# The block form of v moved from ScalarE's copies to DMAs inside SBUF in a small-field attention kernel

## The chip, the cores and the metric

The kernel runs on all 8 cores of one Trainium2 chip. The cores work on separate slices of the batch and exchange nothing. The metric is the device time of one launch in microseconds, which the slowest core sets. The time before is 158.26 us, the median of 3 runs (156.57 to 161.02).

## The reference

Self-attention among the 40 fields of each of 2048 samples, with 4 heads of 32 and 64 inputs per field, all in float32:

```python
def _L0_rec_ref(x, Wq, bq, Wk, bk, Wv, bv, Wr, br):
    B, F, E = x.shape                       # 2048, 40, 64
    H, D = (HEADS, ATT)                     # 4, 32
    q = (jnp.einsum('bfe,oe->bfo', x, Wq) + bq).reshape(B, F, H, D)
    k = (jnp.einsum('bfe,oe->bfo', x, Wk) + bk).reshape(B, F, H, D)
    v = (jnp.einsum('bfe,oe->bfo', x, Wv) + bv).reshape(B, F, H, D)
    scale = 1.0 / jnp.sqrt(jnp.float32(E))
    att = jnp.einsum('bfhd,bghd->bhfg', q, k) * scale
    att = jax.nn.softmax(att, axis=-1)
    out = jnp.einsum('bhfg,bghd->bfhd', att, v).reshape(B, F, H * D)
    res = jnp.einsum('bfe,oe->bfo', x, Wr) + br
    return jax.nn.relu(out + res)
```

## The kernel before

A core has 256 samples and takes them 8 at a time, in 32 steps. The 8 samples of a step form 4 pairs; the two samples of a pair are its two sides, and side `s` lies in partitions 64*s to 64*s+39 of what has fields in the partitions. All of x (5.2 MB a core) has room in SBUF (`x_raw`), so it is loaded without waiting for anything.

The program has no scheduler. Each engine has its own list of instructions, written out in a loop over groups n = 0 to 36, and semaphores join them. A group mixes stages of several steps: the queries and keys of step n, the scores of step n-1 (`LAG_SCORES`), the shift by the maxima of step n-2, the attention of step n-3 (`LAG_ATTEND`), the sum with the residual of step n-4 and the store of step n-5 (`LAG_STORE`).

- SP (from L177): loads the biases, the weights and x in six chunks of 1, 1, 2, 4, 8 and 16 steps (`chunks_of`, L42), all issued at the start; then, for each step, it waits for `y_ready` and stores y by two DMAs of 40 rows, one a side (L192).
- DVE: rounds x to its high part (`high_part`, L359), copies the keys out of PSUM (`kT`, L394), takes the maxima (L398 to L413) and normalises (`normalise`, L418 and L424).
- POOL: the low part of x (L203), the diagonal blocks of the maxima (`m_diag`, L214), the sum with the residual (`y_sum`, L223), and at the start the memsets of `x_high`, `x_low` and `v_bd`.
- PE, in a group: queries and keys (L456 into `o_bank`), 64 small matmuls for the scores (L500 into `s_buf`), 32 for the attention (L544 into `o_bank`), two for the shift (L523), then eight for values and residual (L456 into `vr_bank`).
- ACT, in a group: the copy of the queries (`qT`, L263), then v and the residual out of `vr_bank` (`values_and_residual`, L273 and L278), a swap of maxima (`m_swap`, L289), two exponentials (`pT`, L297) and the relu (`y_rows`, L305).

The attention of a head multiplies the exponentials of two samples at once: their keys lie below each other in the 128 partitions, so v stands in a block form, `v_bd`, with the member m = 0 of a stack in partitions 0 to 63 and columns of its own, m = 1 in partitions 64 to 127, and zeros elsewhere. A 33rd column per head holds ones and gives the sum of the exponentials. The values come out of PSUM by side, not by member, so ACT fills a step's `v_bd` by four copies of 64 partitions, one for each side and member:

```python
for side in range(SIDES):
    for m in range(MEMBERS):
        nc.scalar.copy(v_bd[HALF * m:HALF * (m + 1), n % VB, side::SIDES, :, m, 0:DIM],
                       vr_bank[HALF * side:HALF * (side + 1), m::MEMBERS, 0:OUT]...)
```

`v_bd` has 3 buffers (`VB`); each is cleared once by POOL (L243), and ACT writes its column of ones once (L330). `vr_bank` has one buffer: PE's `values_and_residual(n)` waits until ACT has read that of step n-1 (`v_ready`, `r_ready`). Ahead of the first step PE runs eleven matmuls on zeros (L553).

Of the kernel before, what the change touches and what calls it, by code (L numbers as in the profile page):

```python
# [12 lines left out]
CORES = 8  # L13
# [14 lines left out]
VW = DIM + 1  # L28
# [7 lines left out]

C_PICK, C_REAL, C_MEMBER, C_ALL = 0, QUAD, QUAD + 1, QUAD + 1 + MEMBERS

XB, VB, RB, YB = 4, 3, 4, 4


def chunks_of(steps):  # L42

    sizes, left = [], steps
    while left:
        size = min(left, max(1, sum(sizes)))
        sizes.append(size)
        left -= size
    return sizes


def attention_kernel(nc, xT_in, w_in, bias_in, const_in, out):
# [5 lines left out]
    with ExitStack() as ctx:  # L58
# [6 lines left out]
        def sem(name):  # L65
            return ctx.enter_context(nc.semaphore(name))
# [18 lines left out]
        qT = sb("qT", [P, 2, TOK])  # L85
        v_bd = sb("v_bd", [P, VB, STACKS, HEADS, MEMBERS, VW])
        res = sb("res", [P, RB, PAIRS * OUT])
# [25 lines left out]
        v_cleared = sem("v_cleared")  # L113
        sums_set = sem("sums_set")
        bias_made = sem("bias_made")
# [14 lines left out]
        r_ready = sem("r_ready")  # L130
        v_ready = sem("v_ready")
        m_parted = sem("m_parted")
        m_swapped = sem("m_swapped")
# [15 lines left out]
        GROUPS = STEPS + LAG_STORE  # L149
        V_PARTS = SIDES * MEMBERS  # L150

        LAST = STEPS - 1
# [23 lines left out]
        @block.sync  # L176
        def _(sp):  # L177
            def load(c):
                steps = slice(FIRST[c], FIRST[c] + CHUNKS[c])
                sp.dma_start(x_raw[:, steps], xT_in[:, steps]).then_inc(x_loaded[c], 16)  # L180

            sp.dma_start(bias_raw[HALF:P], bias_in.to_broadcast([HALF, W_ALL + OUT])).then_inc(bias_loaded, 16)
            sp.dma_start(w_raw[:], w_in).then_inc(w_loaded, 16)
            load(0)
            sp.dma_start(consts[:], const_in).then_inc(const_loaded, 16)
            for c in range(1, len(CHUNKS)):
                load(c)
            for n in range(STEPS):

                sp.wait_ge(y_ready, n + 1)  # L190
                for side in range(SIDES):
                    sp.dma_start(out[n, side], y_rows[HALF * side:HALF * side + FIELDS, n % YB]).then_inc(y_stored[n % YB], 16)  # L192
            for buf in range(YB):

                sp.wait_ge(y_stored[buf], 16 * SIDES * (STEPS // YB))

        @block.gpsimd
        def _(pool):
# [28 lines left out]
            for buf in range(XB):  # L227
# [6 lines left out]
                pool.wait_ge(x_cleared, X_CLEARED * (buf + 1) + 1)  # L234

            pool.wait_ge(bias_made, 2)
            pool.wait_ge(cleared, 2)
# [3 lines left out]
            for buf in range(VB):  # L241

                pool.memset(v_bd[:, buf].rearrange("k a h m v -> k (a h m v)"), 0.0).then_inc(v_cleared, 1)  # L243
                if buf == 0:
                    low_part(1)
# [10 lines left out]
        def _(act):  # L256
# [42 lines left out]
            def relu(n):  # L299
                if n >= YB:  # L300

                    act.wait_ge(y_stored[n % YB], 16 * SIDES * (n // YB))
                if n < LAST:
# [13 lines left out]
            for n in range(GROUPS):  # L317
# [3 lines left out]
                if exists(n):  # L321
                    queries(n)
                if n < VB:
                    if n == 0:
                        act.wait_ge(const_loaded, 16)
                    act.wait_ge(v_cleared, n + 1)
                    for m in range(MEMBERS):

                        rows = slice(HALF * m, HALF * (m + 1))
                        nc.scalar.copy(v_bd[rows, n, :, :, m, DIM],  # L330
                                       consts[rows, C_REAL:C_REAL + 1].unsqueeze(2).to_broadcast([HALF, STACKS, HEADS])).then_inc(sums_set, 1)
                if n - LAG_SCORES == LAST:
# [121 lines left out]
        def _(pe):  # L454
# [53 lines left out]
            def values_and_residual(n):  # L508
                if n >= 1:

                    pe.wait_ge(v_ready, V_PARTS * n)
                    pe.wait_ge(r_ready, n)
# [15 lines left out]
            def attend(n):  # L528
                pe.wait_ge(v_ready, V_PARTS * (n + 1))
                pe.wait_ge(p_ready, 2 * (n + 1))  # L530
                for j in range(STACKS // SIDES):
# [8 lines left out]
                    for h in range(HEADS):  # L540
                        for side in range(SIDES):
# [16 lines left out]
            for n in range(GROUPS):  # L558
# [12 lines left out]
                if n == LAG_SHIFT:  # L571
                    pe.wait_ge(picks_ready, 2 + MEMBERS)
                if n == LAG_ATTEND:
                    pe.wait_ge(sums_set, MEMBERS * VB)
                if exists(n - LAG_ATTEND):
# [42 lines left out]
```

## Time and profile before

| | us |
|---|---|
| median of 3 runs (lowest, highest) | 158.26 (156.57, 161.02) |
| the profiled execution, its own time | 158.51 |
| span of its slowest core (core 0) | 156.7 |
| spans of the 8 cores | 153.7 to 156.7 |
| busy in core 0: PE, ACT, POOL, DVE | 139.4 (89%), 132.1 (84%), 117.1 (75%), 112.5 (72%) |

A span reaches from a core's first to its last instruction; the time of a launch has something around it. PE is the matmul stream, PEld the weight loads beside it. Matmuls are pipelined, so a busy share of PE is not its peak. In waits and chain, "issue" is time in which an engine waited for nothing that the profile shows. The granted clock is a share of TensorE's full speed, whose two levels are 1.2 and 2.4 GHz.

### The profile page before, as it was taken

Reading aid. Unit: us, or ns where it says so; the run is one execution under the profiler, and the core shown is the slowest. Engines: PE = TensorE matmul, PEld = TensorE weight load, DVE = VectorE, ACT = ScalarE, POOL = GpSimd, SP = SyncE. Lnnn points to the kernel's source line nnn. Section 1 sums busy time; section 2 is a strip of 40 time slices with the busy share of each in tenths; the row PEclk is TensorE's granted clock in tenths of the full one; section 3 lists DMA queues with packets and bytes.
Section 4 is the critical chain, followed back from the end, with each engine's and each line's share of the span. In section 5 each row is a group of like instructions: output and inputs, shape, how many; then the busy total and the mean of one; then the engine's idle time right before and its main releaser. Section 6 shows DMA issues by size and latency. Waiting matters only on the chain.

```text
span 156.7 us, 8536 instructions; the slowest of 8 cores (153.7 to 156.7 us)
## 1 busy us (share of the span) xinstructions
PE 139.4 (89%) x3531; PEld 115.9 (74%) x3531; DVE 112.5 (72%) x368; ACT 132.1 (84%) x363; POOL 117.1 (75%) x119
## 2 busy tenths in 40 slices
PE   7489739999999999999999999999999999997850
PEld 2187629888888888888888888888788888885740
DVE  4776616777777777777877777777777778776762
ACT  3438842899999999999999999999989999998681
POOL 7774642688888888888887888888877888856760
PEclk9968996999999999999999999999999999999999
DMA  1899940001110111110111111111111111111123
GB/s 63 221 286 332 350 198 9 6 6 42 48 46 25 66 45 48 41 48 30 36 34 42 46 46 46 48 46 44 46 46 46 40 39 35 33 42 46 48 90 121
DMA packets 4471, 11.48 MB, mean 73 GB/s; under 512 B 912, under 2 KB 1168, under 8 KB 4176
## 3 DMA queue, kind: packets, MB, share of 16 engines
q1 hardware_dynamic: 4432, 10.93, 21.2%
q8 instruction: 28, 0.46, 1.3%
q14 instruction: 11, 0.09, 0.2%
HBM read 5.69 MB, written 5.24 MB: 70 GB/s over the span
## 4 chain that ended last, share of the span: by engine, by line
PE 79%; issue 6%; DVE 4%; POOL 3%; DMA 2%; ACT 2%; POOLq 1%; SPq 0%; DVEq 0%
PE vr_bank L456 21%; PE o_bank L544 20%; PE s_buf L500 19%; PE o_bank L456 11%; PE s_buf L523 8%; DMA w_raw<-w_in 2%; POOL m_diag L214 2%; POOL y_sum L223 1%; DVE y_att L424 1%; POOLq L58 1%; ACT v_bd L273 1%; DVE w_high L368 1%; DVE s_buf L398 1%; DVE y_sum L432 1%; DVE w_first L372 0%
## 5 line engine op out<-in xcount | busy, mean ns | idle before, releaser
L214 POOL TENSOR_TENSOR m_diag<-m_split,ident 128x640 bf16<-128x640 bf16 x32 | 43.9, 1373 | 28.6 <-DVE m_split L413 28.6
L273 ACT COPY v_bd<-vr_bank 64x256 f32<-64x256 f32 x128 | 47.7, 372 | 3.6 <-PE vr_bank L456 1.2
L398 DVE TRANSPOSE_TENSOR_REDUCE s_buf<-s_buf 128x20 f32<-128x640 f32 x32 | 27.7, 865 | 20.6 <-PE s_buf L500 20.6
L223 POOL TENSOR_TENSOR y_sum<-res,y_att 128x512 f32<-128x512 f32 x31 | 39.6, 1279 | 2.6 <-DVE y_att L424 0.5
L500 PE MATMUL s_buf<-qT,kT 32*40 32x40 f32 x2048 | 33.4, 206 | 6.3 <-issue 2.5
L544 PE MATMUL o_bank<-v_bd,pT 128*40 128x66 f32 x1024 | 37.5, 226 | 1.6 <-ACT pT L297 0.8
L500 PEld LDWEIGHTS s_buf<-qT,kT 32*40 32x40 f32 x2048 | 25.7, 116 | 16.6 <-issue 8.5
L456 PE MATMUL vr_bank<-w_first,x_high 128*128 128x256 f32 x128 | 35.3, 307 | 0.9 <-ACT res L278 0.9
L544 PEld LDWEIGHTS o_bank<-v_bd,pT 128*40 128x40 f32 x1024 | 32.1, 119 | 4.0 <-issue 1.5
L456 PE MATMUL vr_bank<-w_second,x_low 128*128 128x256 f32 x128 | 32.6, 287 | 0.0
L424 DVE TENSOR_TENSOR y_att<-o_bank,r_sum 128x256 f32<-128x256 f32 x64 | 27.2, 425 | 4.3
L456 PEld LDWEIGHTS vr_bank<-w_first,x_high 128*128 128x128 f32 x128 | 24.9, 194 | 5.2 <-issue 4.0
L203 POOL TENSOR_TENSOR x_low<-x_raw,x_high 64x320 fp32r<-64x320 f32 x31 | 26.6, 859 | 2.2 <-DVE x_high L359 2.1
L297 ACT ACTIVATE pT<-s_buf 128x320 f32<-128x320 f32 x64 | 24.5, 435 | 2.5 <-PE s_buf L523 1.8
L456 PEld LDWEIGHTS vr_bank<-w_second,x_low 128*128 128x128 f32 x128 | 25.0, 195 | 0.0
L456 PE MATMUL o_bank<-x_high,w_first 128*128 128x320 f32 x64 | 19.9, 318 | 2.3 <-DVE w_first L372 2.3
L456 PE MATMUL o_bank<-x_low,w_second 128*128 128x320 f32 x64 | 19.7, 316 | 0.1
L305 ACT ACTIVATE y_rows<-y_sum 128x512 f32<-128x512 f32 x31 | 19.5, 633 | 0.2
L394 DVE COPY kT<-o_bank 128x320 f32<-128x320 f32 x32 | 15.7, 492 | 5.4 <-PE o_bank L456 3.3
L278 ACT COPY res<-vr_bank 128x512 f32<-128x512 f32 x32 | 18.7, 586 | 0.8
L263 ACT COPY qT<-o_bank 128x320 f32<-128x320 f32 x32 | 13.6, 425 | 3.6 <-PE o_bank L456 3.5
L289 ACT COPY m_swap<-s_buf 32x20 f32<-32x20 f32 x64 | 10.7, 167 | 5.9 <-DVE s_buf L398 4.4
(43 smaller groups left out, 120.0 us busy)
## 6 DMA issues: line engine op xcount, KB each, us to landing
y<-y_rows SPq DMA_DIRECT2D x64, 80.0 KB
x_raw<-xT_in SPq DMA_DIRECT2D x1, 2560.0 KB, 20.3
x_raw<-xT_in SPq DMA_DIRECT2D x1, 1280.0 KB, 12.3
x_raw<-xT_in SPq DMA_DIRECT2D x1, 640.0 KB, 7.8
x_raw<-xT_in SPq DMA_DIRECT2D x2, 160.0 KB, 4.5
x_raw<-xT_in SPq DMA_DIRECT2D x1, 320.0 KB, 6.7
w_raw<-w_in SPq DMA_DIRECT2D x1, 256.0 KB, 3.9
bias_raw<-bias_in SPq DMA_DIRECT2D x1, 160.0 KB, 3.0
```

What stands on the lines that cost most here:

```text
L203: pool.tensor_tensor(tokens(x_low[0:HALF, n % XB]), by_pair(x_raw[0:HALF, n]), tokens(x_high[0:HALF, n % XB]), ALU.subtract).then_inc(x_re ...
L214: pool.tensor_tensor(m_diag[:], m_split[:, n % 2].unsqueeze(2).to_broadcast([P, BLOCKS, QUAD]), ident[:].unsqueeze(1).to_broadcast([P, BLO ...
L223: pool.tensor_tensor(y_sum[:, n % 3], res[:, n % RB], y_att[:, n % 2], ALU.add).then_inc(sum_ready, 1)
L273: nc.scalar.copy(v_bd[HALF * m:HALF * (m + 1), n % VB, side::SIDES, :, m, 0:DIM], vr_bank[HALF * side:HALF * (side + 1), m::MEMBERS, 0:OUT ...
L278: nc.scalar.copy(res[:, n % RB].rearrange("f (i c) -> f i c", c=OUT), vr_bank[:, :, OUT:2 * OUT]).then_inc(r_ready, 1)
L297: nc.scalar.activation(pT[:, n % 2, j], s_buf[n % 2][:, j, 0:TOK], ACT.Exp, scale=SCALE).then_inc(p_ready, 1)
L305: nc.scalar.activation(y_rows[:, n % YB], y_sum[:, n % 3], ACT.Relu).then_inc(y_ready, 1)
L398: nc.vector.tensor_reduce(m_part[n % 2].rearrange("k (t b) -> k t b", t=2), s_buf[n % 2][:, :, 0:TOK].rearrange("k t (b c) -> k t b c", c= ...
L424: nc.vector.tensor_tensor(y_att[:, n % 2, half(j)].rearrange("r (a d) -> r a d", d=DIM), o_part[:, j, :, 0:DIM], r_sum[:, j].unsqueeze(2). ...
L456: return nc.tensor.matmul(to, lhs, rhs, start=(part == 0), stop=(part == 1), skip_group_check=True)
L500: mm = nc.tensor.matmul(s_buf[n % 2][HALF * m:HALF * m + FIELDS, t, at:at + FIELDS], kT[rows, n % 2, FIELDS * b:FIELDS * (b + 1)], qT[rows ...
L544: mm = nc.tensor.matmul(o_bank[HALF * side:HALF * side + FIELDS, j, 0:8 * VW].rearrange("f (m h v) -> f m h v", m=MEMBERS, h=HEADS)[:, :, ...
```

## The change

ACT copies v out of PSUM as it stands, by one copy of 128 partitions, into a new buffer `v_rows` [128, 3, member, 2, head, 33], whose column of ones POOL sets once for all. SP then fills `v_bd` by four DMAs inside SBUF, each of 64 partitions with one run of 264 elements (1056 bytes): side s, member m of `v_rows` goes to the partitions of member m in `v_bd`. The dimensions of `v_bd` are put in the order member, side, stack, head, so that both ends of such a move are whole runs; PE's attention now reads a head as two runs of 33 elements. PE waits for the moves (`v_moved`) where it waited for ACT's copies, and for `vr_bank` it still waits for ACT. The ones of ACT (L330) are gone with their wait in PE.

y is stored with all 128 rows by one DMA a step (256 KB, 24 unused rows a side among them; 160 KB in two before), and the host drops the unused rows. Of x only steps 0 to 7 are loaded at the start (1, 1, 2 and 4 steps); steps 8 to 31 go in loads of two steps, each issued six groups ahead of its first step. The program of SP becomes a loop over the groups.

```diff
+EARLY, AHEAD = 8, 6
+V_MOVED = 4 * 16
@@ chunks_of
-        size = min(left, max(1, sum(sizes)))
+        size = min(left, max(1, sum(sizes)) if sum(sizes) < EARLY else 2)
@@ buffers
-        v_bd = sb("v_bd", [P, VB, STACKS, HEADS, MEMBERS, VW])
+        v_rows = sb("v_rows", [P, VB, MEMBERS, STACKS // SIDES, HEADS, VW])
+        v_bd = sb("v_bd", [P, VB, MEMBERS, SIDES, STACKS // SIDES, HEADS, VW])
@@ sync
             for c in range(1, len(CHUNKS)):
-                load(c)
-            for n in range(STEPS):
+                if FIRST[c] < EARLY:
+                    load(c)
+
+            def spread_values(n):
+                if n >= VB:
+
+                    sp.wait_ge(o_made, 2 * (n - VB + 1))
+                else:
+                    sp.wait_ge(v_cleared, n + 1)
+                sp.wait_ge(v_ready, n + 1)
+                for m in range(MEMBERS):
+                    for side in range(SIDES):
+                        sp.dma_start(v_bd[HALF * m:HALF * (m + 1), n % VB, m, side], v_rows[HALF * side:HALF * (side + 1), n % VB, m]).then_inc(v_moved[n % VB], 16)
+
+            def store(n):
                 sp.wait_ge(y_ready, n + 1)
-                for side in range(SIDES):
-                    sp.dma_start(out[n, side], y_rows[HALF * side:HALF * side + FIELDS, n % YB]).then_inc(y_stored[n % YB], 16)
+                sp.dma_start(out[n], y_rows[:, n % YB]).then_inc(y_stored[n % YB], 16)
+
+            for n in range(GROUPS):
+                if exists(n - LAG_SCORES):
+                    spread_values(n - LAG_SCORES)
+                if n + AHEAD in FIRST and n + AHEAD >= EARLY:
+                    sp.wait_ge(q_ready, n + 1)
+                    load(FIRST.index(n + AHEAD))
+                if exists(n - LAG_STORE):
+                    store(n - LAG_STORE)
@@ gpsimd
+            pool.memset(v_rows[:].rearrange("k b m j h v -> k (b m j h) v")[:, :, DIM:VW], 1.0).then_inc(ones_set, 1)
+            pool.wait_ge(ones_set, 1)
@@ scalar, values_and_residual
                 if n >= VB:
-                    act.wait_ge(o_made, 2 * (n - VB + 1))
-                for side in range(SIDES):
-                    for m in range(MEMBERS):
-
-                        nc.scalar.copy(v_bd[HALF * m:HALF * (m + 1), n % VB, side::SIDES, :, m, 0:DIM],
-                                       vr_bank[HALF * side:HALF * (side + 1), m::MEMBERS, 0:OUT].rearrange("k j (h d) -> k j h d", d=DIM)).then_inc(v_ready, 1)
+                    act.wait_ge(v_moved[n % VB], V_MOVED * (n // VB))
+                else:
+                    act.wait_ge(ones_set, 1)
+                nc.scalar.copy(v_rows[:, n % VB, :, :, :, 0:DIM].rearrange("k m j h d -> k j m h d"),
+                               vr_bank[:, :, 0:OUT].rearrange("k (j m) (h d) -> k j m h d", m=MEMBERS, d=DIM)).then_inc(v_ready, 1)
@@ tensor, attend
-                pe.wait_ge(v_ready, V_PARTS * (n + 1))
+                pe.wait_ge(v_moved[n % VB], V_MOVED * (n // VB + 1))
...
-                                                  v_bd[:, n % VB, SIDES * j + side, h],
+                                                  v_bd[:, n % VB, :, side, j, h],
```

On ACT one step in the middle of the program reads so before:

```order
L263 COPY qT<-o_bank 128x320
L273 COPY v_bd<-vr_bank 64x2x4x32 x4
L278 COPY res<-vr_bank 128x512
L289 COPY m_swap<-s_buf 32x20 x2
L297 ACTIVATE pT<-s_buf 128x320 x2
L305 ACTIVATE y_rows<-y_sum 128x512
```

and so with the change:

```order
L288 COPY qT<-o_bank 128x320
L297 COPY v_rows<-vr_bank 128x2x2x4x32
L302 COPY res<-vr_bank 128x512
L313 COPY m_swap<-s_buf 32x20 x2
L321 ACTIVATE pT<-s_buf 128x320 x2
L329 ACTIVATE y_rows<-y_sum 128x512
```

Four copies of v became one; the rest of ACT's order is the same.

SP from its third load of x on, before (with what each instruction waits for):

```order
L180 DMA x_raw<-xT_in 128x320
L180 DMA x_raw<-xT_in 128x640
L180 DMA x_raw<-xT_in 128x1280
L180 DMA x_raw<-xT_in 128x2560
L180 DMA x_raw<-xT_in 128x5120
L192 DMA y<-y_rows 40x512 [waits y_ready]
L192 DMA y<-y_rows 40x512
L192 DMA y<-y_rows 40x512 [waits y_ready]
L192 DMA y<-y_rows 40x512
```

and with the change, from the load of steps 4 to 7 on:

```order
L183 DMA x_raw<-xT_in 128x1280
L202 DMA v_bd<-v_rows 64x264 [waits v_ready,v_cleared]
L202 DMA v_bd<-v_rows 64x264 x3
L202 DMA v_bd<-v_rows 64x264 [waits v_ready,v_cleared]
L202 DMA v_bd<-v_rows 64x264 x3
L183 DMA x_raw<-xT_in 128x640 [waits q_ready]
L202 DMA v_bd<-v_rows 64x264 [waits v_ready,v_cleared]
L202 DMA v_bd<-v_rows 64x264 x3
L202 DMA v_bd<-v_rows 64x264 [waits v_ready,o_made]
L202 DMA v_bd<-v_rows 64x264 x3
L183 DMA x_raw<-xT_in 128x640 [waits q_ready]
L202 DMA v_bd<-v_rows 64x264 [waits v_ready,o_made]
```

The two large loads left the start; four moves of v a step (the first with the wait, three behind it) and the loads of two steps stand between the stores.

PE at the attention of step 0 and the shift behind it, before:

```order
L544 MATMUL o_bank<-v_bd,pT 40x2x33 [waits p_ready,q_ready,v_ready,sums_set]
L544 MATMUL o_bank<-v_bd,pT 40x2x33 x7
L544 MATMUL o_bank<-v_bd,pT 40x2x33 [waits k_ready,q_ready]
L544 MATMUL o_bank<-v_bd,pT 40x2x33 x7
L523 MATMUL s_buf<-m_diag,pick 104x320 [waits diag_ready]
L523 MATMUL s_buf<-m_diag,pick 104x320
```

and with the change:

```order
L559 MATMUL o_bank<-v_bd,pT 40x2x33 [waits q_ready,p_ready,v_moved0]
L559 MATMUL o_bank<-v_bd,pT 40x2x33 x7
L559 MATMUL o_bank<-v_bd,pT 40x2x33 [waits k_ready,q_ready]
L559 MATMUL o_bank<-v_bd,pT 40x2x33 x7
L538 MATMUL s_buf<-m_diag,pick 104x320 [waits diag_ready]
L538 MATMUL s_buf<-m_diag,pick 104x320
```

Nothing moved on PE. The attention waits for the DMAs of v (`v_moved0`) in place of ACT's copies.

## Rows read from the trace of the kernel before

**Rows 1.** Cores: span and mean granted TensorE clock of two cores

```profile
core 0: 156.7 us, clock 0.976
...
core 6: 154.5 us, clock 0.970
```

**Rows 2.** Windows, core 0: us, PE, PEld, DVE, ACT, POOL busy, clock, DMA, GB/s

```profile
16.00:20.00 4.00, 2.92 (x72) 2.42 (x60) 2.60 (x8) 3.55 (x12) 2.77 (x3) 1.00 1.04 364
20.00:24.00 4.00, 1.51 (x50) 1.34 (x51) 0.82 (x1) 1.52 (x4) 1.16 (x2) 0.87 0.43 167
24.00:28.00 4.00, 4.00 (x66) 3.52 (x62) 2.51 (x11) 1.75 (x6) 1.52 (x2) 0.71 0.00 0
40.30:61.10 20.80, 20.36 (x568) 17.41 (x560) 16.18 (x56) 19.91 (x56) 17.44 (x16) 1.00 0.13 43
```

**Rows 3.** Timeline of PE, core 0: start us, us, in brackets idle before

```profile
18.29 0.42 PE L456 MATMUL o_bank<-x_high,w_first 128*128 128x320 f32 x1
...
22.59 0.54 PE L500 MATMUL s_buf<-qT,kT 32*40 32x40 f32 x31 [2.49 <-issue]
...
26.86 0.30 PE L456 MATMUL o_bank<-x_high,w_first 128*128 128x320 f32 x1
```

**Rows 4.** Waits (us in total, times, longest): core 6, 12 to 28; core 0, start

```profile
PE vr_bank L456 <- ACT res L278: 1.5, 2, 0.7
...
PEld s_buf L500 <- issue: 0.6, 3, 0.2
...
PE vr_bank L456 <- ACT res L278: 0.9, 1, 0.9
```

**Rows 5.** Timeline of one step, core 0: start us, us, engine, line, operation

```profile
100.31 0.59 ACT L278 COPY res<-vr_bank 128x512 f32<-128x512 f32 x1
...
100.67 0.48 PE L523 MATMUL s_buf<-m_diag,pick 128*104 128x320 bf16 x2
...
101.01 0.19 PEld L456 LDWEIGHTS vr_bank<-w_first,x_high 128*128 128x128 f32 x1 [0.17 <-issue]
...
102.87 1.57 ACT L273 COPY v_bd<-vr_bank 64x256 f32<-64x256 f32 x4
...
103.78 1.01 PE L544 MATMUL o_bank<-v_bd,pT 128*40 128x66 f32 x28
```

**Rows 6.** Timeline of a step in which ACT was early, core 0

```profile
41.78 0.58 ACT L278 COPY res<-vr_bank 128x512 f32<-128x512 f32 x1
...
42.33 0.48 PE L523 MATMUL s_buf<-m_diag,pick 128*104 128x320 bf16 x2
42.53 0.39 PE L456 MATMUL vr_bank<-w_first,x_high 128*128 128x256 f32 x1
```

**Rows 7.** Groups of the page: busy us, mean ns of one, idle before

```profile
L273 ACT COPY v_bd<-vr_bank 64x256 f32<-64x256 f32 x128 | 47.7, 372 | 3.6 <-PE vr_bank L456 1.2
...
L278 ACT COPY res<-vr_bank 128x512 f32<-128x512 f32 x32 | 18.7, 586 | 0.8
```

**Rows 8.** DMA issues: KB each, median us to landing

```profile
x_raw<-xT_in SPq DMA_DIRECT2D x2, 160.0 KB, 4.5
...
w_raw<-w_in SPq DMA_DIRECT2D x1, 256.0 KB, 3.9
```

**Rows 9.** Timeline of SP: start us, us of issuing and waiting

```profile
1.36 0.58 SPq L183 DMA_DIRECT2D w_raw<-w_in  x1
1.99 0.42 SPq L180 DMA_DIRECT2D x_raw<-xT_in  x1
...
2.92 2.63 SPq L180 DMA_DIRECT2D x_raw<-xT_in  x5
...
151.84 2.92 SPq L192 DMA_DIRECT2D y<-y_rows  x6
```

**Rows 10.** Timeline of the tail, core 0

```profile
147.24 1.55 ACT L273 COPY v_bd<-vr_bank 64x256 f32<-64x256 f32 x4
...
150.66 1.00 PEld L544 LDWEIGHTS o_bank<-v_bd,pT 128*40 128x40 f32 x32 [1.10 <-issue]
```

More of the change, by code:

```diff
@@ L34 @@
 BIAS_HIGH, BIAS_LOW = HALF, HALF + QUAD
-C_PICK, C_REAL, C_MEMBER, C_ALL = 0, QUAD, QUAD + 1, QUAD + 1 + MEMBERS
+C_PICK, C_MEMBER, C_ALL = 0, QUAD, QUAD + MEMBERS
 XB, VB, RB, YB = 4, 3, 4, 4
+EARLY, AHEAD = 8, 6
+V_MOVED = 4 * 16
 def chunks_of(steps):
@@ L113, in attention_kernel @@
         v_cleared = sem("v_cleared")
-        sums_set = sem("sums_set")
+        ones_set = sem("ones_set")
         bias_made = sem("bias_made")
@@ L131, in attention_kernel @@
         v_ready = sem("v_ready")
+        v_moved = [sem(f"v_moved{i}") for i in range(VB)]
         m_parted = sem("m_parted")
@@ L149, in attention_kernel @@
         GROUPS = STEPS + LAG_STORE
-        V_PARTS = SIDES * MEMBERS
         LAST = STEPS - 1
@@ L186, in _ @@
             for c in range(1, len(CHUNKS)):
-                load(c)
-            for n in range(STEPS):
-                sp.wait_ge(y_ready, n + 1)
-                for side in range(SIDES):
-                    sp.dma_start(out[n, side], y_rows[HALF * side:HALF * side + FIELDS, n % YB]).then_inc(y_stored[n % YB], 16)
+                if FIRST[c] < EARLY:
[10 more added lines that the diff above has]
+            def store(n):
+                sp.wait_ge(y_ready, n + 1)
+                sp.dma_start(out[n], y_rows[:, n % YB]).then_inc(y_stored[n % YB], 16)
[7 more added lines that the diff above has]
+                    store(n - LAG_STORE)
             for buf in range(YB):
-                sp.wait_ge(y_stored[buf], 16 * SIDES * (STEPS // YB))
+                sp.wait_ge(y_stored[buf], 16 * (STEPS // YB))
         @block.gpsimd
@@ L241, in _ @@
             for buf in range(VB):
-                pool.memset(v_bd[:, buf].rearrange("k a h m v -> k (a h m v)"), 0.0).then_inc(v_cleared, 1)
+                pool.memset(v_bd[:, buf].rearrange("k m s j h v -> k (m s j h v)"), 0.0).then_inc(v_cleared, 1)
                 if buf == 0:
@@ L300, in relu @@
                 if n >= YB:
-                    act.wait_ge(y_stored[n % YB], 16 * SIDES * (n // YB))
+                    act.wait_ge(y_stored[n % YB], 16 * (n // YB))
                 if n < LAST:
@@ L322, in _ @@
                     queries(n)
[L323 to L331, printed above, removed]
                 if n - LAG_SCORES == LAST:
@@ L509, in values_and_residual @@
                 if n >= 1:
-                    pe.wait_ge(v_ready, V_PARTS * n)
+                    pe.wait_ge(v_ready, n)
                     pe.wait_ge(r_ready, n)
@@ L572, in _ @@
                     pe.wait_ge(picks_ready, 2 + MEMBERS)
-                if n == LAG_ATTEND:
-                    pe.wait_ge(sums_set, MEMBERS * VB)
                 if exists(n - LAG_ATTEND):
@@ L600 @@
         consts[p, C_PICK + p % QUAD] = -1.0
-        consts[p, C_REAL] = 1.0 if p % HALF < FIELDS else 0.0
         consts[p, C_MEMBER + p // HALF] = 1.0
@@ L612 @@
             for name, a in per_core[0].items()]
-    args.append(nc.dram_tensor("y", (steps, SIDES, FIELDS, PAIRS * OUT), _mybir.dt.float32, kind="ExternalOutput").ap())
+    args.append(nc.dram_tensor("y", (steps, SIDES * HALF, PAIRS * OUT), _mybir.dt.float32, kind="ExternalOutput").ap())
     attention_kernel(nc, *args)
     r = run_bass_kernel_spmd(nc, per_core, core_ids=list(range(CORES)))
-    rows = np.stack([result["y"] for result in r.results]).reshape(CORES * steps, SIDES, FIELDS, PAIRS, OUT)
+    rows = np.stack([result["y"] for result in r.results]).reshape(CORES * steps, SIDES, HALF, PAIRS, OUT)[:, :, :FIELDS]
     return np.ascontiguousarray(rows.transpose(0, 3, 1, 2, 4)).reshape(batch, FIELDS, OUT)
```

## The prediction

> **What bounds the kernel now.** The cores come first [rows 1]: the slowest span is 156.7 us (core 0), yet core 6 needs 154.5 for the same program, so a core can lose something that is not work. The profiled execution took 158.51 us, 1.8 more than its slowest span, beside the median of 158.26. Sums are made on spans, and 1.8 is added at the end.
>
> The windows [rows 2] split the span. From 40 to 61 us PE and ACT are both nearly full: 20.36 and 19.91 of 20.8 us for 5 steps, 4.16 us a step; DVE has 16.2, POOL 17.4. Before that core 0 has a hole: PE does 1.51 us of work from 20 to 24, and in 24 to 28 its granted clock is 0.71, which mixes the two levels. The DMA share is 1.04 until 20 and 0.43 in 20 to 24, so the hole comes while the big loads of x run out.
>
> The timeline of PE names it [rows 3]: 2.49 us of idle time before 22.59, amid the scores of step 2, put down to "issue". No engine is waited for; PE's instructions aren't there. The projections of one step and of the next start at 18.29 and 26.86, 8.57 us apart where a step takes 4.16: 4.4 us lost, the stall itself and the work at the lower clock behind it. The waits differ by core [rows 4]: in core 6 no "issue" before the scores is longer than 0.2 us.
>
> Which of PE and ACT paces a step? The chain lists only PE, because a wait below its resolution is merged into the work. The timeline of one step [rows 5] decides. The copy of `res` ends at 100.90, the first weight load for `vr_bank` starts 0.11 behind it, at 101.01, and that is 0.34 behind the shift (100.67). Where ACT was early [rows 6], `res` ended at 42.36, beside the shift (42.33), and the `vr_bank` matmul started 0.20 behind the shift. So PE waits about 0.15 us in each step for ACT's copy of `res`. The loop closes: from the end of `res` to the next copy of v 1.97 (PE's matmuls and `qT`), 1.60 for four copies of v, 0.59 for `res`: 4.16. Without ACT in it PE alone would need 4.16 - 0.15 = 4.01.
>
> **The change part by part.** *ACT.* Four copies of 64x256 (372 ns each, 1.60 us with their gaps) become one of 128x512. The nearest row is `res`, the same shape out of the same bank: 586 ns [rows 7]. The runs of 32 in the destination are as before. ACT gets 1.0 us a step back, but the step gets only PE's wait, since PE is next; POOL and DVE have over 0.6 us of room. There are some 27 steady steps: 27 x 0.15 = **-4.0**. Bounds: 0, if another wait stands right behind; and 27 x 0.25 = -6.7, if half of PE's idle time left in [rows 2] went too, 0.1 a step.
>
> *Startup.* In core 6 PE waits 1.5 us in two places for `res`, in core 0 0.9 in one [rows 4]. ACT's copies are 1.0 shorter ahead of each, and the six copies of ones are gone from ACT, so the waits go: **-1.5** and **-0.9**. POOL's new memset is 48 elements a row, long before PE takes what follows it: nothing.
>
> *Loads.* Steps 8 to 31, 3.9 MB, no longer queue at the start; 1.3 MB of x stay. At the 364 GB/s of [rows 2] the queue is empty near 8 us, 12 us before the missing instructions are wanted. In the middle, at a DMA share of 0.13, there is no hole. So it goes, with its clock loss: **-4.4** in core 0, **-0.3** in core 6 (0.2 and a little beside it). A later load is issued four steps, some 16 us, before DVE rounds it.
>
> *SP.* Per step it now issues four moves, a store of 128 rows and half a load. Issuing w (128 rows) took 0.58 us, the first x 0.42, five of x 2.63, so 0.53 each [rows 9]. I take 0.50 for a move of 64 rows, between 0.42 and 0.58. Sum: 2.0 + 0.58 + 0.27 = 2.85 us of 4.01. SP's order is ACT's, so nothing waits behind something that comes later.
>
> *The round trip of v.* A step's plain copy is done at about 103.5 (102.87 + 0.6); its attention comes two steps after the one at 103.78 [rows 5], at 112.1. That leaves 8.6 us for issue (2.0) and landing. In the rows w (256 KB) landed after 3.9, x (160 KB) after 4.5, queued behind others [rows 8]; a move has 68 KB. Even 4.5 leaves 2 us. In bytes: a share of 0.13 moves 43 GB/s now; stores grow by 1.6, x adds 164 KB and the moves 270 KB a step, a share near 0.55. In the middle the detour is hidden.
>
> The Trainium skill speaks against this split. "DMA: Bandwidth & Descriptors", Rules for kernel authors, says that two transfers to disjoint partition halves serialize, and "SBUF — State Buffer", The DMA setup-cost knee, prices each at about 2 us plus its bytes over 436 GB/s. Four in series would be 4 x 2.15 = 8.6 us, an estimate by that page, and would use up just the slack. The trace disagrees on the fixed part: w issued at 1.36 landed at 5.26, x issued at 1.99 at 6.5, only 1.2 us apart though each took about 4 [rows 8, 9].
>
> *The tail.* Here nothing hides the detour. The last copy of v started at 147.24 [rows 10]. ACT's four copies before the last maxima are 1.0 shorter, but DVE and the shift allow that chain only about 0.3: 147.0. With 0.6 for the copy and 2.0 for the issues it is 149.6. Landing: the last stores' issue ends at 154.76 [rows 9] and the span at 156.7, so at most 1.9: 151.5. Attention of step 31 started at 150.66: **+0.8**. Bounds: -0.3 (landing 0.8 or less) and +3.4 (landing 4.5). One final store for two: even.
>
> *PE.* Attention reads v in two runs of 33 instead of one of 66. Projections read x in runs of 40, 320 columns in 0.30 us [rows 3], no slower than 256 contiguous ones in 0.39 [rows 6]: nothing.
>
> Sum, core 0: 156.7 - 0.9 - 4.4 - 4.0 + 0.8 = 148.2. Core 6: 154.5 - 1.5 - 0.3 - 4.0 + 0.8 = 149.5. The slowest core sets the time: 149.5 + 1.8 = **151.3 us**.
>
> **The rivals.** About 2% is what a measurement of this kernel can tell from no change: 155.3 us or less is faster.
>
> B, the hole stays, since instructions are late for a reason of their own. For: core 6 had the same loads and no hole, so loads alone don't decide. Against: with far more instructions fetched later, none is seen at the low DMA share. Core 0: 148.2 + 4.4 + 1.8 = 154.4.
>
> C, the step stays at 4.16, since another wait (`kT`, the maxima through DVE and POOL, the sequencer) stands behind `res`. For: PE's wait is so short that a third limit could be as close. Against: the 0.20 of [rows 6] came about with all else running. Core 6: 149.5 + 4.0 + 1.8 = 155.3, on the border.
>
> D, both: 154.4 + 4.0 = 158.4, no change.
>
> E, slower: SP becomes the pace. With i for one move its period is 4i + 0.85; it passes 4.01 at i = 0.79, makes up the whole gain (7.2 us over 27 steps, a step of 4.28) at i = 0.86, and at i = 1.0 a step takes 4.85: 151.3 + 27 x 0.84 = 174.0. For: an issue inside SBUF is in no row. Against: the dearest issue of 128 rows is 0.58.
>
> **How the numbers follow.** Forecast 0.61, B 0.13, C 0.13, D 0.08, E 0.05. Faster by over 2%: 0.61 + 0.13 + over half of C = 0.82; within 2%: D and the rest of C, 0.13; slower: E, 0.05. Low end: 151.3 less 2.7 (PE's small gaps) and 1.1 (the tail free): 147.5. High end: C with 0.7 more at the tail: 156.0. D and E stay outside, with 0.13 of the chance.
>
> **What would show it.** Granted clock 1.00 from 20 to 28 us in core 0 and no "issue" over 1 us there; 4.01 from step to step in the middle; `vr_bank` 0.20 behind the shift; ACT with 3.2 us of work a step and waits in front of `qT` or v; issues of 0.42 to 0.58 on SP; the last attention waiting for a DMA by 0.5 to 1.5 us. Wrong would be: an attention in the middle that waits for a DMA, SP without waits, or a step still at 4.16 while ACT idles.

## The result, and the profile after

The changed kernel takes 163.79 us (median of 6 runs, 160.83 to 166.07) against 158.25 us before on the same chip (6 runs, 156.47 to 161.02): a ratio of 1.024 with an interval from 1.016 to 1.032. The two medians alone would give 1.035; executions of either kernel fall into a fast and a slow state, every ratio in this document is taken from fast ones only (two of the six here), and the profiles of the kernel before, of e4 and of e17 are of slow ones. The forecast was 151.3 us and faster; the change is slower, by 1.6 to 3.2%. The profiled execution took 161.03 us. Its cores, beside those of [rows 1]:

```profile
core 0: 152.4 us, clock 0.975
core 1: 159.2 us, clock 0.972
core 2: 155.5 us, clock 0.967
core 3: 156.5 us, clock 0.965
core 4: 159.0 us, clock 0.943
core 5: 152.4 us, clock 0.960
core 6: 156.2 us, clock 0.951
core 7: 155.0 us, clock 0.971
```

Before, the cores differed by 3.0 us; now by 6.8. Core 0 became 4.3 us faster, others slower, and the slowest sets the time: the mean span of the eight cores rose only from 155.2 to 155.8 us. So something irregular was added. What was forecast for the regular part of the middle came about. The windows of core 0, in the columns of [rows 2]:

```profile
20.00:24.00 4.00, 3.91 (x112) 3.46 (x110) 3.18 (x12) 2.48 (x7) 2.52 (x3) 1.00 0.32 75
24.00:28.00 4.00, 3.85 (x110) 3.30 (x108) 3.07 (x11) 2.23 (x7) 3.29 (x4) 1.00 0.51 144
40.30:61.10 20.80, 20.36 (x578) 18.08 (x574) 16.81 (x56) 15.11 (x40) 17.77 (x16) 1.00 0.57 154
```

The hole at 20 us is gone in this core, with its clock (cores 1, 5 and 7 keep a stall of 0.6 to 1.0 us between 23 and 26 us). From 40 to 61 us ACT has 15.1 us of work for 19.9, and the DMA share is 0.57 for 0.13. One undisturbed step in core 1, beside [rows 5]:

```profile
94.69 0.59 ACT L297 COPY v_rows<-vr_bank 128x512 f32<-128x512 f32 x1
...
95.16 0.61 ACT L302 COPY res<-vr_bank 128x512 f32<-128x512 f32 x1
...
96.65 0.48 PE L538 MATMUL s_buf<-m_diag,pick 128*104 128x320 bf16 x2
...
96.86 0.39 PE L471 MATMUL vr_bank<-w_first,x_high 128*128 128x256 f32 x1
```

`res` ends at 95.77, 0.9 us before the shift; the `vr_bank` matmul starts 0.21 behind the shift. PE no longer waits for ACT. The distances from one step's queries to the next, worked out from the starts of PE's instructions, show what came on top (core 1; the slower steps lie between steps of 4.03 to 4.05):

```text
before  2.18 3.39 5.29 5.50 4.17 4.17 4.21 4.16 4.16 4.16 4.16 4.14 4.15 4.20 4.15 ...
after   3.19 3.30 2.93 4.38 4.89 4.05 4.05 6.62 4.77 4.04 4.03 4.03 5.80 4.19 4.03 ...
        ... 4.04 5.18 4.04 5.65 4.05 4.12 4.03 4.03 4.03 4.04
```

The 4.89, 6.62, 4.77, 5.80, 5.18 and 5.65 and small ones beside them lose 8.8 us in 27 steps. Core 1 is the worst: over all eight cores the last 27 distances sum to 115.1 us on average, for 112.6 before and about 109.1 with no slow step. The timeline of PE at the 6.62 (in brackets the idle time before):

```profile
37.91 1.01 PE L559 MATMUL o_bank<-v_bd,pT 128*40 128x66 f32 x28
40.55 0.32 PE L559 MATMUL o_bank<-v_bd,pT 128*40 128x66 f32 x4 [1.63 <-issue]
40.80 0.50 PE L538 MATMUL s_buf<-m_diag,pick 128*104 128x320 bf16 x2
41.00 0.51 PE L471 MATMUL vr_bank<-w_first,x_high 128*128 128x256 f32 x1
```

PE stops 1.63 us inside one attention, after 28 of 32 equal matmuls, and the profile names nothing that it waits for. The windows behind it, in the columns of [rows 2]:

```profile
41.50:44.50 3.00, 3.00 (x42) 2.67 (x42) 1.32 (x7) 1.94 (x6) 2.22 (x2) 0.50 0.40 124
45.00:49.00 4.00, 3.91 (x123) 3.45 (x118) 3.24 (x11) 2.55 (x8) 1.70 (x2) 1.00 0.48 99
```

After the idle time PE is full but at a granted clock of 0.50, the lower level; it is back at 1.00 by 45. Such a stall is what [rows 3] showed once at 20 us; now one of over 0.6 us comes two to five times a core. Four of these stalls (near 40 us in cores 1, 3 and 4, at 24 us in core 5) are followed by 3.4 us at half clock; the others cost little more than themselves (the one of 1.55 us at 62.8 us in core 1 makes a step of 5.80). The DMAs by queue, from 37 to 38 us, show what PE waits for:

```profile
q1 hardware_dynamic: 39, 0.09, 71.0%
q8 instruction: 1, 0.02, 13.5%
```

Queue 8 carries instructions, in packets of 16 KB, one every 4.5 us (median), and is counted on the same 16 DMA engines as queue 1 (28 packets in a span, as before). The packet of this window runs from 37.06 to 39.22, and PE goes on 1.33 us after its end. Put beside all idle times of PE over 0.6 us from 20 to 140 us in the eight cores, the trace's packets give: in 26 of 28, PE goes on 1.3 to 1.6 us after a queue 8 packet has landed (the other two lie at 138 us and are the tail's own wait). The five holes of the kernel before fit too (1.3 to 1.45 us).

The second loss is in the tail, core 1, beside [rows 10]:

```profile
148.22 0.59 ACT L297 COPY v_rows<-vr_bank 128x512 f32<-128x512 f32 x1
...
149.20 2.57 SPq L202 DMA_DIRECT2D v_bd<-v_rows  x4
...
153.27 1.58 PE L559 MATMUL o_bank<-v_bd,pT 128*40 128x66 f32 x32 [2.44 <-DMA v_bd<-v_rows]
```

From the start of the copy to the attention it is 5.05 us: 0.98 until SP begins, 2.57 for four issues, 1.50 from there to the attention. From the last queries to the end it is 17.9 to 19.6 us (mean 18.3), for 16.8 to 18.3 (mean 17.3) before. The page's DMA issues (KB each, median us to landing):

```profile
v_bd<-v_rows SPq DMA_DIRECT2D x128, 66.0 KB, 2.4
y<-y_rows SPq DMA_DIRECT2D x32, 256.0 KB, 3.8
x_raw<-xT_in SPq DMA_DIRECT2D x13, 320.0 KB, 4.4
```

### The profile page after: what moved, and what is told of

Same layout as the page of the kernel before. It is cut to its first block, busy times and chain, and to the rows that moved or that the text cites. A ratio compares the mean times of both kernels' runs of the same rounds, so it can differ in the third digit from the quotient of the medians.

```text
span 159.2 us, 8584 instructions; the slowest of 8 cores (152.4 to 159.2 us)
## 1 busy us (share of the span) xinstructions
PE 137.6 (86%) x3531; PEld 117.4 (74%) x3531; DVE 112.0 (70%) x368; ACT 99.9 (63%) x261; POOL 117.1 (74%) x120
## 4 chain that ended last, share of the span: by engine, by line
PE 77%; issue 7%; DVE 7%; DMA 4%; ACT 2%; SPq 2%; DVEq 0%; ACTq 0%
PE s_buf L515 20%; PE o_bank L559 19%; PE vr_bank L471 18%; PE o_bank L471 12%; PE s_buf L538 7%; DMA w_raw<-w_in 3%; DVE s_buf L413 2%; DMA v_bd<-v_rows 1%; SPq L202 1%; DVE y_att L439 1%; DVE w_high L383 1%; ACT pT L321 1%; ACT m_swap L313 1%; DVE y_sum L447 1%; DVE r_sum L433 0%
## 5 line engine op out<-in xcount | busy, mean ns | idle before, releaser
L559 PE MATMUL o_bank<-v_bd,pT 128*40 128x66 f32 x1024 | 36.9, 223 | 5.9 <-issue 3.0
L515 PE MATMUL s_buf<-qT,kT 32*40 32x40 f32 x2048 | 33.9, 206 | 6.7 <-issue 3.1
L559 PEld LDWEIGHTS o_bank<-v_bd,pT 128*40 128x40 f32 x1024 | 31.4, 116 | 8.4 <-issue 4.1
L471 PE MATMUL vr_bank<-w_first,x_high 128*128 128x256 f32 x128 | 36.3, 315 | 0.0
L471 PE MATMUL o_bank<-x_high,w_first 128*128 128x320 f32 x64 | 20.7, 331 | 3.5 <-DVE w_first L387 3.5
L471 PE MATMUL o_bank<-x_low,w_second 128*128 128x320 f32 x64 | 20.5, 326 | 0.0
L297 ACT COPY v_rows<-vr_bank 128x512 f32<-128x512 f32 x32 | 19.0, 593 | 1.8 <-PE vr_bank L471 1.8
L329 ACT ACTIVATE y_rows<-y_sum 128x512 f32<-128x512 f32 x31 | 19.6, 635 | 0.1
L302 ACT COPY res<-vr_bank 128x512 f32<-128x512 f32 x32 | 19.4, 606 | 0.0
L409 DVE COPY kT<-o_bank 128x320 f32<-128x320 f32 x32 | 15.7, 492 | 4.9 <-PE o_bank L471 4.1
```

What stands on the lines that cost most here:

```text
L297: nc.scalar.copy(v_rows[:, n % VB, :, :, :, 0:DIM].rearrange("k m j h d -> k j m h d"), vr_bank[:, :, 0:OUT].rearrange("k (j m) (h d) -> k ...
L302: nc.scalar.copy(res[:, n % RB].rearrange("f (i c) -> f i c", c=OUT), vr_bank[:, :, OUT:2 * OUT]).then_inc(r_ready, 1)
L329: nc.scalar.activation(y_rows[:, n % YB], y_sum[:, n % 3], ACT.Relu).then_inc(y_ready, 1)
L471: return nc.tensor.matmul(to, lhs, rhs, start=(part == 0), stop=(part == 1), skip_group_check=True)
L515: mm = nc.tensor.matmul(s_buf[n % 2][HALF * m:HALF * m + FIELDS, t, at:at + FIELDS], kT[rows, n % 2, FIELDS * b:FIELDS * (b + 1)], qT[rows ...
L559: mm = nc.tensor.matmul(o_bank[HALF * side:HALF * side + FIELDS, j, 0:8 * VW].rearrange("f (m h v) -> f m h v", m=MEMBERS, h=HEADS)[:, :, ...
```

## The experiments

Two theories for the late instructions. T1: PE's instruction packets share the DMA engines with the added transfers and get there late. T2: the faster step itself uses instructions faster than they come. "DMA share" below is the busy share of the 16 DMA engines from 28 to 138 us, "late" is the sum of PE's waits put down to "issue" in the same stretch, and "v" is the same for PE's waits on the moves; each is the mean of the eight cores of one profile. One profile each, and single cores scatter from 0 to 7 us, so only differences of over 1 us are read.

| | ratio to before | interval | DMA share | late, us | v, us |
|---|---|---|---|---|---|
| before | | | 0.13 | 0.04 | 0 |
| the change | 1.024 | 1.016 to 1.032 | 0.56 | 3.5 | 0 |
| e1 moves only | 1.036 | 1.020 to 1.051 | 0.40 | 1.2 | 0.8 |
| e2 no moves | 0.976 | 0.969 to 0.984 | 0.30 | 1.1 | 0 |
| e3 late loads only | 0.999 | 0.994 to 1.004 | 0.24 | 0.9 | 0 |
| e4 tail by ScalarE | 0.995 | 0.990 to 1.001 | 0.57 | 3.9 | 0.1 |
| e5 stores of 40 rows | 1.044 | 1.033 to 1.056 | 0.51 | 4.5 | 0.6 |
| e6 spare moves | 1.024 | 1.013 to 1.035 | 0.39 | 0.9 | 0 |
| e7 two moves | 0.982 | 0.973 to 0.990 | 0.44 | 1.7 | 0 |
| e8 relu on DVE | 1.023 | 1.018 to 1.028 | 0.13 | 0.6 | 0 |
| e9 and late loads | 1.013 | 1.008 to 1.018 | 0.23 | 0.5 | 0 |
| e11 tail, stores of 40 | 1.040 | 1.028 to 1.051 | 0.51 | 2.1 | 1.9 |
| e12 and moves of 40 | 1.067 | 1.048 to 1.086 | 0.36 | 1.1 | 4.7 |
| e13 and single loads | 1.106 | 1.096 to 1.116 | 0.33 | 0.1 | 11.5 |
| e14 tail, moves of 40 | 0.999 | 0.993 to 1.005 | 0.43 | 1.5 | 0.4 |
| e15 tail, half early | 1.006 | 1.001 to 1.011 | 0.53 | 3.1 | 0.7 |
| e16 tail, moves of 40, half early | 0.988 | 0.975 to 1.002 | 0.41 | 1.5 | 0.6 |
| e17 e16 again | 0.978 | 0.971 to 0.985 | 0.41 | 1.6 | 0.4 |

Read down the last columns, the table is the strongest sign for T1: at a share of up to 0.40 PE is late by 1.2 us at most, at 0.41 to 0.44 by 1.5 to 1.7, above 0.5 by 2.1 to 4.5. The share, the packets and the bytes move together in these runs, so which of them counts is not separated.

**e1, e2, e3: the parts alone.** e1 has the moves with all loads at the start and stores of 40 rows; e2 is the change without the moves and without the waits for them, so v doesn't reach the attention; e3 is the kernel before with the late loads.

```diff
# e2
-                        sp.dma_start(v_bd[HALF * m:HALF * (m + 1), n % VB, m, side], v_rows[...])
+                        pass
-                pe.wait_ge(v_moved[n % VB], V_MOVED * (n // VB + 1))
+                pe.wait_ge(v_cleared, VB)
```

> The moves of v alone: x is loaded as before (all six loads at the start) and y is stored as before (two DMAs of 40 rows); v goes by ACT's one copy and four moves a step. Theory 1 (PE's instructions are fetched over the same DMA engines, and bursts on them make the fetch late): the hole near 20 us comes back under the big loads (1 to 2.5 us of issue in most cores); in addition the first attention waits for its moves behind 3.9 MB of loads in the same queue, until 20 us or more; in the middle, without late loads and with smaller stores, the issue stalls of PE are about half of what the change had. Time 158 to 162 us. Theory 2 (the stalls of the middle come from the faster step, which runs ahead of a fetch that takes its own time, whatever the DMA engines do): stalls as many as with the change.

> The change without its moves: ACT's plain copy, the late loads, the store of 128 rows stay; nothing fills the block form of v and nobody waits for it (it holds ones, so the attention is left out of the result). Theory 1: middle issue stalls of PE fall to under 1 us a core, the step is 4.04 throughout, the last attention does not wait for a DMA (2.2 to 3.5 us less), 148 to 151 us. Theory 2: the middle stalls stay at 2 to 6 us a core, since the step is as fast, and the time is 155 to 158.

> The kernel before with only the late loads of x (steps 0 to 7 at the start, then two steps at a time, six groups ahead). Theory 1: the hole near 20 us goes in every core (no issue over 0.5 us there), the step stays at 4.16, the middle has few or no stalls, 154 to 156 us. Theory 2 says nothing of the loads; if the hole at 20 us were of the instruction stream's own making it would stay, at 158.

e2 has the step of 4.03 to 4.04 and all else of the change, and 1.1 us of late instructions where the change has 3.5. So the faster step alone does not make them late, and T2 falls as the main cause. The moves, with the wait for them, cost 0.047 of the time: on the mean core 4.4 us in the middle (115.1 for 110.7 in 27 steps) and 1.8 in the tail (18.3 for 16.5). e3 shows why the end of the hole brought so little: it is gone in all cores, but 0.9 us of late instructions a core stand in the middle, where there were none. e1 has a wait of its own: the first moves queue behind the big loads. This is the line of core 0 (12 to 28 us); in the other cores it is 3.5 to 6.7 us.

```profile
PE o_bank L556 <- DMA v_bd<-v_rows: 6.3, 1, 6.3
```

That wait, and not late instructions, makes e1 slow. Its last 27 steps take 110.9 us, as good as the 110.7 of e2 with no moves at all. (Its "v" of 0.8 in the table is the same wait, reaching past 28 us.) So the late loads are needed by the moves at the start; alone they are worth nothing. But beside the moves they cost in the middle: e1 and e5 differ in the loads alone, and PE is late by 1.2 us without late loads and by 4.5 with them. Their windows from 28 to 138 us in core 1, in the columns of [rows 2]:

```profile
28.00:138.00 110.00, 107.33 (x2938) 94.85 (x2934) 86.52 (x295) 79.42 (x211) 91.50 (x79) 0.99 0.40 103
```

```profile
28.00:138.00 110.00, 101.61 (x2814) 89.14 (x2803) 82.12 (x276) 76.14 (x202) 88.80 (x77) 1.00 0.52 136
```

**e6, e7: the dose.** e6 adds four moves a step between two spare buffers to the kernel before; nobody waits for them but the end. e7 makes two of the change's four moves, so half of v is missing.

> The kernel before plus four moves a step between two spare buffers, of the size and shape of the moves of v, issued by SP after ACT's copy of the residual; no engine waits for them but SP. Step 4.16, ACT as before. Theory 1: issue stalls of PE appear in the middle, 2 us or more a core, and the time goes up to 160 to 163. Theory 2: no stalls in the middle, 158 us.

> The change with two of its four moves a step (those into the upper half of the block form are left out, which keeps ones there, so half of the attention's values are left out of the result). Theory 1 in its dose form (PE's fetch is late by what else stands on the DMA engines at that moment): middle issue stalls between those of no moves (0 to 1.7 us a core, mean 1.0) and four (2.1 to 6.1, mean 3.8), about 2 us a core; the last attention waits about 1.2 us less than with four. Rival (the moves do no harm as traffic; it is the wait for them that does): stalls as with four, since PE still waits for moves in the same way.

The moves of e6 alone cost 2.4%: about 2 us at the end, where its last moves are waited for, and in seven cores 1.2 to 3.7 us of stalls between 20 and 29 us, beside the big loads; after 30 us instructions are hardly late (0.2 us). e7 lies between none and four: 1.1, 1.7, 3.5 us late, 0.976, 0.982, 1.024; the first two are too close to be told apart in how late PE is, and part of the time comes from the tail, which takes 16.5 us in seven cores of e7 as it does in e2. So it is mostly moves together with loads, early or late, that make instructions late; for the size of the stores no run shows an effect. A part for the faster step stays open: after 30 us e6 with steps of 4.16 is late by 0.2 us and e1 with 4.04 by 1.2 at the same share, and no run has moves and late loads at the slower step.

**e4: the last step's v by ScalarE.**

```diff
+                if n == LAST:
+                    act.wait_ge(o_made, 2 * (n - VB + 1))
+                    for side in range(SIDES):
+                        for m in range(MEMBERS):
+                            done = nc.scalar.copy(v_bd[...], vr_bank[...])
+                    done.then_inc(v_ready, 1)
```

> The change, but the block form of the last step's v is written by ACT's four copies as before, with no move. If the round trip at the end is what costs there, the last attention waits 0.8 us (for its exponentials, as before the change) in place of 2.2 to 3.5 for the moves, and the span from the last queries to the end falls from 17.9 to about 16.6 in an undisturbed core; the middle keeps its stalls (2 to 6 us of issue a core). Time 1.5 us below the change. If the end is held by something else (the stores, the exponentials), no difference.

Its last attention (core 1) waits no longer for a DMA:

```profile
147.31 1.12 PE L570 MATMUL o_bank<-v_bd,pT 128*40 128x66 f32 x32 [0.83 <-ACT pT L329]
```

From the last queries to the end it is 16.5 us in most cores, against 17.9 to 19.6 in the change. That accounts for 1.4 to 3.1 us. The gain in time, 2.8%, is 4.5 us, and what the rest is was not settled: the middle is no better than in the change (115.3 us for 27 steps against 115.1).

**e5, e11, e12, e13: less on the DMA engines.** e5 stores y as before, by two DMAs of 40 rows. e11 is that together with e4. e12 is e11 with moves of 40 rows instead of 64, and e13 is e12 with loads of one step at a time.

```diff
# e12
-   sp.dma_start(v_bd[HALF * m:HALF * (m + 1), n % VB, m, side], v_rows[HALF * side:HALF * (side + 1), n % VB, m])
+   sp.dma_start(v_bd[HALF * m:HALF * m + FIELDS, n % VB, m, side], v_rows[HALF * side:HALF * side + FIELDS, n % VB, m])
```

> The change with y stored as before, by two DMAs of 40 rows a step (160 KB) in place of one of 128 rows (256 KB); moves and late loads stay. T1 (the load on the DMA engines makes PE's instructions late): the bytes of a step fall from 690 to 594 KB, so the late instructions of PE between 28 and 138 us fall a little, from a mean of 3.5 us a core to about 2.5 to 3, and the ratio to before from 1.024 to about 1.015; the wait of the last attention stays at 2.2 us or more. T2 (the faster step itself does it): both as in the change.

> The change with both the last step's v written by ScalarE and stores of 40 rows. If the two add up: 0.995 less 0.01, so 0.985 of before, with a last attention that waits no more than 1 us. If the stores' size costs nothing: 0.995 as with the tail alone.

> As e11_tail_store40, and each move takes only the 40 rows with fields (160 packets and 169 KB a step in place of 256 and 270 KB); the other rows stay zero. T1: the fewer packets stand on the DMA engines, the fewer instructions are late: PE's late instructions between 28 and 138 us at about 2 us a core, near the 1.7 of two moves of 64 rows, and a ratio near 0.98. If it is the number of DMAs that counts and not what they carry: as e11_tail_store40.

> As e12_move40, with the later loads one step at a time (160 KB each) instead of two. If bursts are what makes instructions late, fewer than in e12_move40 are late (1 to 1.5 us a core) and it is 0.5% faster; if the mean load on the DMA engines counts, the same. SyncE has one more issue in every second step, 0.6 us of some 4 that it has room for.

All four missed on the time, and told most. In e12 and e13 the late instructions did go, to 1.1 and 0.1 us, but the time rose to 1.11 of before, because the attention now waits for moves. (These two say less on T1 than it seems: with those waits a step takes 4.4 and 4.6 us on average, and at a slower pace PE's instructions may be late less easily.) In e5 two stores of 40 rows for one of 128 lower the DMA share only from 0.56 to 0.51, so no great change in the late instructions was to be expected. SP's timeline in e12, core 1:

```profile
65.94 0.56 SPq L183 DMA_DIRECT2D x_raw<-xT_in  x1
66.55 0.91 SPq L207 DMA_DIRECT2D y<-y_rows  x2
67.56 3.02 SPq L202 DMA_DIRECT2D v_bd<-v_rows  x4
70.63 1.05 SPq L207 DMA_DIRECT2D y<-y_rows  x2
71.78 3.01 SPq L202 DMA_DIRECT2D v_bd<-v_rows  x4
74.83 0.56 SPq L183 DMA_DIRECT2D x_raw<-xT_in  x1
```

SP never pauses, and two steps take 8.89 us, 4.45 each, against 4.03 that PE needs. This is rival E, brought about by smaller DMAs: one of 40 rows costs 0.75 us to issue, where one of 64 rows costs 0.63 and 0.73 in the two groups of the change below (0.58 by the median of all). The same step of the change:

```profile
60.18 0.34 SPq L206 DMA_DIRECT2D y<-y_rows  x1
61.19 2.51 SPq L202 DMA_DIRECT2D v_bd<-v_rows  x4
63.74 0.57 SPq L183 DMA_DIRECT2D x_raw<-xT_in  x1
65.95 0.35 SPq L206 DMA_DIRECT2D y<-y_rows  x1
66.96 2.92 SPq L202 DMA_DIRECT2D v_bd<-v_rows  x4
```

Here SP pauses from 64.31 to 65.95. The Trainium skill, "Perfetto Trace Analysis", What "DMA-bound" means, names this case: an issuing engine whose row is solid with DMA issues is itself the bound. The trace of e12 agrees, with a DMA share of only 0.37 from 40 to 80 us. On why fewer rows cost more, "DMA: Bandwidth & Descriptors", Why a DMA increments its semaphore by 16 and not by 1, says that a DMA runs on the largest number of engines up to 16 that divides its rows, and that the issuer itself adds what is missing to the 16 counts of the semaphore. By that page 40 rows would run on 10 engines, and the issuer would add six counts. No run here shows it engine by engine; it would fit both the dearer issue and the fewer late instructions.

**e14, e15, e16, e17: within SP's budget.** e14 is e4 with moves of 40 rows, so it keeps the single store of 128 rows; e15 is e4 with x of steps 0 to 15 at the start (`EARLY = 16`); e16 is both; e17 is the kernel of e16 measured again.

> The change with the last step's v by ScalarE and moves of 40 rows; y is stored by one DMA of 128 rows as in the change. SyncE is the pace of e12_move40 (four moves at 0.72, two stores at 0.47, half a load 0.28 and gaps: 4.3 us or more against a step of 4.03): then one store less (0.4) brings it to 3.9, just below the step, and most of the attention's waits for moves go (from 4.7 us a core to 1 or 2), with late instructions between e12's 1.1 and e4's 3.9 us a core; ratio 0.99 to 1.02. If the 40-row moves themselves are what is slow to land, the waits stay at 4 us or more and the ratio at 1.05 or above.

> As e4_tail_by_act, but x of steps 0 to 15 is loaded at the start (1, 1, 2, 4 and 8 steps) and only steps 16 to 31 later. If the later loads beside moves and stores make the late instructions of the first half, the stalls between 33 and 45 us go, but one may come back at about 20 us or the first attention may wait behind the load of 8 steps; late instructions between 28 and 138 us fall from 3.9 to about 2.5 us a core and the ratio from 0.995 to about 0.985. If the moves alone make them late, no change there.

> e14 and e15 together: SyncE also has four issues fewer between 10 and 45 us. If both theories hold: the lowest of these three, ratio 0.98 to 1.00. If SyncE's issues pace it still, slower than e15_tail_early16.

> The same kernel as e16_tail_early16_move40, measured in more rounds. If the causes found are all of the loss, what is left of late instructions (about 1.5 us a core, more in the slowest) against the gain of the shorter step leaves a ratio of 0.985 to 0.99, with 1 outside the interval. If e16's time was a lucky draw: 0.995 to 1.005, as e14_tail_move40 had.

e14 differs from e12 only in its store: one issue less brings the waits for moves from 4.7 to 0.4 us and the ratio from 1.067 to 0.999. So SP's issues were the cause of those waits. The moves of 40 rows cut the late instructions from 3.9 to 1.5 us (e4 to e14) and from 3.1 to 1.5 (e15 to e16), there with the time from 0.006 over the kernel before to 0.012 under. e15 missed on the time and on the sum (3.1 us for 2.5 expected). Where it has no late load, from 28 to 46 us, PE is late by 0.4 us for 1.3 in e4; later it is late as much (2.7 for 2.5). That points to the loads, though 0.9 us is within the scatter, and a third of the late loads gone is not enough. The repaired kernel was measured twice: 0.988 with 1 just inside the interval (e16), and 0.978 with 1 outside it (e17). It beats the change clearly, and the kernel before by about 1 and 2% in the two measurements.

**e8, e9: the shorter step without DMAs.** To get ACT out of PE's way with no added transfer, DVE took the relu of steps 0 to 26 (e8), with late loads in e9.

> The kernel before with ACT relieved in another way: the relu of steps 0 to 26 (0.58 us of ACT a step) goes to DVE, in its idle time before the maxima; all DMAs are as before. If ACT alone held the step, it goes to 4.04 as in the change, with no DMA added: 27 x 0.12 = 3.3 us less, 154.5 to 156 us, the hole near 20 us as before. Rival (the step of 4.04 needs the moves' removal of v from ACT, because the loop over the values and the residual binds and not ACT's total): the step stays at 4.16, since the relu lies outside that loop, and 158.

> The relu on DVE (as in the run above) and the late loads of x. If both gains hold: step 4.04, no hole near 20 us, middle stalls about 1 us a core as with no moves: 152.5 to 155 us, below both kernels. If the relu gives nothing, 156 to 158, as late loads alone.

e8 gave 1.023, e9 1.013: the step became 4.28 us with DVE busy for 77.4 of 83 us (core 7 of e8, 45 to 128 us), so it was not shortened and they say nothing on T2. The group of e8:

```profile
L442 DVE TENSOR_SCALAR y_rows<-y_sum 128x512 f32<-128x512 f32 x27 | 25.6, 947 | 0.1
```

## Why the prediction was wrong, by its steps

- *Loads and round trip*, the step that failed: "In the middle, at a DMA share of 0.13, there is no hole", and from it "In the middle the detour is hidden". The share of 0.13 was the kernel's before, while the same text works out "near 0.55" after; it came out at 0.57. The detour's own latency is hidden there (no wait for a move in the middle), as said; what the added transfers do to PE's instructions was priced at nothing. They make 27 steps 8.8 us longer in the slowest core and 6.0 on the mean core, with the half clock behind some stalls; without the moves it is 1.6 on the mean core (e2). Shown by e2 (1.1 us late for 3.5), by e5 against e1, by the rise of "late" with the DMA share over all runs, and by the landing of a queue 8 packet ahead of each stall.
- *The sum* nearly holds without that: 159.2 less 8.8 of slow steps is 150.4 for the slowest core, where 149.5 was forecast. But no run reached it: even e2, with no moves and no wait in the tail, took 154.2 us, 2.9 above the forecast, with 1.1 us of late instructions left.
- *Startup*, missed where it counted: -0.9 and the hole's -4.4 came true in core 0 (from the first queries to those of step 4 it takes 13.6 us for 18.7). In core 6, on which the forecast rested, -1.5 and -0.3 were said, and it became 0.8 longer (15.7 for 14.9). PE's waits for `res` are gone there, but the granted clock is 0.50 up to 18 us, where it was 0.98 from 12 us on before; core 4 does the same. Why the clock rises later there is open.
- *ACT*, right: PE's wait went, the step is 4.03 to 4.05 for a forecast 4.01 (27 undisturbed steps give 3.5 us for 4.0), and `vr_bank` starts 0.21 behind the shift for 0.20. The copy of v takes 593 ns, forecast from 586. C falls.
- *The hole at 20 us*, right in place, wrong in worth: it went with its clock, but e3 (0.999) shows that the late loads hand much of the gain back in the middle (on its mean core the start is 2.1 us shorter than before and the middle 1.0 longer). B, the hole stays, fell with it. But B's remark that instructions can be late for more than the big loads was to the point, and the argument set against it, none seen at the low share, was the flaw, since the share did not stay low.
- *The tail*, right in sum and partly by luck: +0.8 with bounds -0.3 and +3.4 was said, and it became 1.0 longer in core 0 (17.9 for 16.8) and on the mean core. Its parts were off and made up for each other: landing was 1.5 (taken 1.9 at most), but four issues took 2.57 (taken 2.0), and SP began 0.39 behind the copy's end (taken 0). The attention waited 2.2 to 3.5 us for the moves, where 0.5 to 1.5 was said. What was overlooked is what the tail could be: 16.5 us, by e4, with the last step left to ACT.
- *SP*, mis-sized: 0.50 taken for a move, and the groups show a median of 0.58, with some up to 2.75. It left SP with pauses, so E didn't come in the change. e12 and e13 are E, at an issue of 0.75, below the 0.79 that E was given, since two stores and the gaps between issues count too.
- *Moves in series* would have taken 8.6 us, the estimate from the Trainium skill ("DMA: Bandwidth & Descriptors", Rules for kernel authors, with the fixed cost of "SBUF — State Buffer", The DMA setup-cost knee). The trace disagrees: from the first issue of the tail (149.20) to the attention it is 4.07 us, so the four overlap.
- Open: the packets of queue 8 themselves take 1.3 us on average in the change and 1.1 before, up to 2.4. The rest of their lateness lies ahead of the packet, where the trace shows nothing. Also open is why e5 took more time than the change (1.044 for 1.024): its attentions wait 0.6 us for moves behind the second store, which is not enough.

## What to carry to other kernels

Price an added DMA three times: its landing, its issue on the engine that sends it, and what it does to the instruction packets of an engine whose program is long and unrolled. That nothing is late at a DMA share of 0.13 says nothing of 0.57. In this kernel the loss grew with the share, and it was small up to 0.40. Where single cores lose time at random, look at the slowest one: the mean span hardly moved here. Where a detour over DMA is hidden in the steady part, take it out of the last step, and change the size of DMAs only with an eye on the sender's time per step.

## What the runs showed of the hardware

- PE goes on 1.3 to 1.6 us after a queue 8 packet has landed, in 26 of 28 stalls. One stall of 1.63 us is followed by 3.4 us at half clock and makes a step of 6.62 for 4.04 us; one of 1.55 us is not, and makes 5.80.
- PE's late instructions from 28 to 138 us grow with the busy share of the DMA engines: 0.04 us a core at 0.13, 1.1 at 0.30, 1.7 at 0.44, 3.5 at 0.56.
- A DMA of 64 rows inside SBUF takes 0.58 us (median) to issue, one of 40 rows 0.72; the rows of the groups of SP in the change and in e12:

```profile
L202 SPq DMA_DIRECT2D v_bd<-v_rows x128: 461/582/2752, 13.5 to 151.2; - x128
```

```profile
L202 SPq DMA_DIRECT2D v_bd<-v_rows x124: 706/717/2544, 11.4 to 155.8; - x124
```

- A relu of 128x512 in float32 takes DVE 947 ns (e8), where the same relu on ACT takes 635 (the change).
